# Routing of the first 24 token tiles placed in the attention's last sequence, 76 expert tiles, inputs fetched six tiles ahead

## The edit

The routing becomes shared code for both parts. Part 0's logits, softmax, choice, ranking, places, owners and weights are called in ticks of the attention's last sequence and of the drain behind it, with the scatters of its first five token tiles; part 1's stay in the expert stage, ahead of the shared jobs on VectorE. The tiles go from 51 + 27 to 50 + 26, the shared jobs run in the order 0 to 15, the first six tile inputs are asked for at the start and later ones six ahead in the queue's order, and the last normalisation has two buffers.

```diff
-PART_TILES = [3 * n * 128 // SLOT + NE for n in PART_TOKENS]
+PART_TILES = [(3 * n * 128 + NE * (SLOT - 1)) // SLOT for n in PART_TOKENS]
 ...
 attention:
+    FLIP_SOON_AT = {16: (0, 0), 17: (0, 1), 18: (1, 0), 19: (1, 1)}
+    LOGITS_AT = {16: range(0, 16), 18: range(16, 20), 20: range(20, 24)}
+    SCATTER_AT = {4: (0, 3), 11: (3, 5)}
 ...
+            def logits(l):
+                if l == 16:
+                    pe.wait_ge(R.loaded, 16 * 3)
+                    pe.wait_ge(max_done, max_base(NQ - 1) + MAX_COUNT[3])
+                last_turned = {16: (NB - 3, (1, 1)), 18: (NB - 2, (0, 1)), 20: (NB - 2, (1, 1))}[l]
+                pe.wait_ge(side_free, SIDE_JOB["flip", last_turned] + 1)
+                logits_pe(nc, R, S, XT, LOGITS_AT[l])
 ...  TensorE
+                if b == NB - 1 and l in LOGITS_AT:
+                    logits(l)
+                if (b, l) == (NB - 1, 24):
+                    rank_pe(nc, pe, R, S)
+                if (b, l) == (NB, 5):
+                    pe.wait_ge(R.pos_ready, 1)
+                    turn_weights_pe(nc, pe, R, S, ident)
 ...  ScalarE
+                if (b, l) == (NB - 1, 21):
+                    exponentials_act(nc, act, R, S)
+                if (b, l) == (NB, 5):
+                    keep_weights_act(nc, act, R, S)
 ...  GpSimd
+                if b == NB and l in SCATTER_AT:
+                    pool.wait_ge(R.index_ready, 1)
+                    scatter_pool(nc, R, XN, slots, SCATTER_ORDER[slice(*SCATTER_AT[l])])
 ...  VectorE
+                if (b, l) == (NB - 1, 20):
+                    dve.wait_ge(R.loaded, 16 * 3)
+                    dve.wait_ge(R.count_ready, 5)
+                    dve.wait_ge(R.logits_ready, 1)
+                    dve.wait_ge(lo_ready, NQ * 2)
+                    steps.prepare()
+                if (b, l) == (NB - 1, 21):
+                    steps.softmax()
+                    steps.choose_three()
+                    steps.order_chosen()
+                if (b, l) == (NB - 1, 25):
+                    steps.places()
+                    steps.owners()
+                if (b, l) == (NB, 3):
+                    steps.weights()
 ...
 experts:
+    AHEAD = 2
+    SENT_BEFORE = 5
-    JOBS = [("shared", n) for n in (0, 1, 2, 3, 12, 4, 5, 13, 6, 7, 14, 8, 9, 15, 10, 11)]
+    JOBS = [("shared", n) for n in range(SHARED)]
 ...  DMA queue
-            for r in range(RING):
+            for r in range(RING + AHEAD):
                 fetch(r)
 ...
-                for t in COMBINE_BEHIND.get(r - 2, []):
+                for t in COMBINE_BEHIND.get(r - 4, []):
 ...
-                if r + RING < ROUTED:
-                    fetch(r + RING)
+                if r + RING + AHEAD < ROUTED:
+                    fetch(r + RING + AHEAD)
 ...  TensorE
+            logits_pe(nc, R, S, XT, range(S.n))
 ...
-                if i == 1:
-                    rank(1)
-                if i == 2:
-                    turn_weights(1)
+                if i == 3:
+                    rank_pe(nc, pe, R, S)
+                if i == 4:
+                    turn_weights_pe(nc, pe, R, S, ident)
+                if i == 7:
                     pe.wait_ge(cwT_ready, 2)
 ...  GpSimd
-            for n in range(SHARED):
-                if n in (0, OWN):
-                    pool.wait_ge(index_ready, 1 if n == 0 else 2)
-                for t in pair(n):
-                    ...
+            scatter_pool(nc, R, XN, xs, [t for n in range(OWN) for t in pair(n)][SENT_BEFORE:])
+            pool.wait_ge(R.index_ready, 2)
+            scatter_pool(nc, R, XN, xs, [t for n in range(OWN, SHARED) for t in pair(n)])
 ...  VectorE
-            for part in range(PARTS):
-                softmax(part)
-                choose_three(part)
-                places(part)
-                owners(part)
-            for part in range(PARTS):
-                weights(part)
+            routing = RoutingSteps(nc, dve, R, S)
+            routing.prepare()
+            routing.softmax()
+            routing.choose_three()
+            routing.order_chosen()
+            routing.places()
+            routing.owners()
+            routing.weights()
             dve.wait_ge(experts_loaded, 16 * NE)
```

More of the change, by code:

```diff
@@ L25, with part_of, tokens_of @@
 PART_TOKENS = (24, 8)
-PART_TILES = [3 * n * 128 // SLOT + NE for n in PART_TOKENS]
+PART_TILES = [(3 * n * 128 + NE * (SLOT - 1)) // SLOT for n in PART_TOKENS]
+FIRST_TILE = [sum(PART_TILES[:part]) for part in range(PARTS)]
+FIRST_TOKENS = [sum(PART_TOKENS[:part]) for part in range(PARTS)]
+ROUTED = sum(PART_TILES)
+NT = TOK // 128
+PAIR = 256
+SHARED = TOK // PAIR
+OWN = PART_TOKENS[0] // 2
+LARGEST = PART_TOKENS[0] * 128 // SLOT
+def part_of(r):
+    return 1 if r >= FIRST_TILE[1] else 0
+def tokens_of(part):
+    return slice(FIRST_TOKENS[part], FIRST_TOKENS[part] + PART_TOKENS[part])
@@ new lines, in tiles_of, with pair, __init__ @@
+def tiles_of(part):
+    return slice(FIRST_TILE[part], FIRST_TILE[part] + PART_TILES[part])
+def pair(n):
+    first = 8 * (n // 4) + n % 4
+    return first, first + 4
+class Routing:
+    def __init__(self, sb, sem):
+        self.rw = sb("r_rw", [128, 2, 16])
+        self.rb = sb("r_rb", [128, 16])
+        self.pads = sb("r_pads", [128, 9])
+        self.upper = sb("r_upper", [128, 128], BF16)
+        self.ones = sb("r_ones", [128, 128], BF16)
+        self.steps = sb("r_steps", [128, LARGEST])
+        self.tiles = sb("r_tiles", [128, PART_TILES[0]])
+        self.rows = sb("r_rows", [16, 1])
+        self.sel = sb("r_sel", [128, NT, 16], BF16)
+        self.cwT = sb("r_cwT", [128, NCH, 128])
+        self.need = sb("r_need", [128, 16])
+        self.incl = sb("r_incl", [128, 16])
+        self.base = sb("r_base", [128, 16])
+        self.ones_row = sb("r_ones_row", [128, 16])
+        self.slot = sb("r_slot", [128, 3, NT])
+        self.index = sb("r_index", [128, 3, NT], mybir.dt.uint32)
+        self.weight = sb("r_weight", [128, 3, NT])
+        self.expert = sb("r_expert", [128, ROUTED])
+        self.expert_int = sb("r_expert_int", [128, ROUTED], mybir.dt.int32)
+        self.is_expert = sb("r_is_expert", [16, ROUTED])
+        self.spare = sb("r_spare", [128, 4])
+        self.loaded = sem("r_loaded")
+        self.const_ready = sem("r_const_ready")
+        self.count_ready = sem("r_count_ready")
+        self.fresh = sem("r_fresh")
+        self.logits_ready = sem("r_logits_ready")
+        self.route = sem("r_route")
+        self.exp_ready = sem("r_exp_ready")
+        self.exp_wanted = sem("r_exp_wanted")
+        self.sel_ready = sem("r_sel_ready")
+        self.cw_ready = sem("r_cw_ready")
+        self.cw_turned = sem("r_cw_turned")
+        self.cwT_ready = sem("r_cwT_ready")
+        self.weight_ready = sem("r_weight_ready")
+        self.ranked = sem("r_ranked")
+        self.pos_ready = sem("r_pos_ready")
+        self.index_ready = sem("r_index_ready")
+        self.expert_ready = sem("r_expert_ready")
+        self.sent = [sem(f"r_sent{n}") for n in range(SHARED)]
+        self.steps_done = 0
@@ new lines, with __init__ @@
+class RoutingScratch:
+    def __init__(self, part, take, P, raw, rank, count, turned):
+        n = PART_TOKENS[part]
+        self.part, self.n = part, n
+        self.logits = take(n * 16).rearrange("p (t e) -> p t e", e=16)
+        self.expd = take(n * 15).rearrange("p (t e) -> p t e", e=15)
+        both = take(max(n * 48, PART_TILES[part] * NE))
+        self.probs = both[:, 0:n * 24].rearrange("p (t e) -> p t e", e=24)
+        self.rest = both[:, n * 24:n * 48].rearrange("p (t e) -> p t e", e=24)
+        self.best = take(n * 8).rearrange("p (t e) -> p t e", e=8)
+        self.chosen = take(n * 8).rearrange("p (t e) -> p t e", e=8)
+        self.cw = take(n * 32).rearrange("p (t e) -> p t e", e=32)
+        self.count_row = take(n * 16)
+        self.count = self.count_row.rearrange("p (t e) -> p t e", e=16)
+        self.restart_row = take(n * 16)
+        self.restart = self.restart_row.rearrange("p (t e) -> p t e", e=16)
+        self.ordinal = take(n * 16).rearrange("p (t e) -> p t e", e=16)
+        self.pos = take(n * 16).rearrange("p (t e) -> p t e", e=16)
+        self.term = self.logits
+        self.ended = both[:, 0:PART_TILES[part] * NE].rearrange("p (k e) -> p k e", e=NE)
+        self.over = take(16 * LARGEST).rearrange("p (e s) -> p e s", s=LARGEST)
+        self.top = take(n)
+        self.total = take(n)
+        bank, at = raw
+        self.raw_at = P[:, bank, at:at + n * 16]
+        self.raw = self.raw_at.rearrange("p (t e) -> p t e", e=16)
+        bank, at = rank
+        self.rank_at = P[:, bank, at:at + n * 16]
+        self.rank = self.rank_at.rearrange("p (t e) -> p t e", e=16)
+        bank, at = count
+        self.counted = P[:, bank, at:at + 16]
+        self.turned = [P[:, bank, at:at + width] for bank, at, width in turned]
@@ new lines, in logits_pe, with rank_pe @@
+def logits_pe(nc, R, S, XT, tiles):
+    first = FIRST_TOKENS[S.part]
```

(260 more changed lines are left out.)

237 lines of the change are left out of this document (47 added, 190 removed).

## The computation

```python
xt = x.reshape(n, d)
shared = relu(xt @ sW1 + sb1) @ sW2 + sb2
probs = softmax(xt @ router_W + router_b)
top_p, top_i = top_k(probs, 3)
cw = zeros((n, 15)).at[arange(n)[:, None], top_i].set(top_p)
h = relu(einsum('nd,edh->neh', xt, eW1) + eb1)
ye = einsum('neh,ehd->ned', h, eW2) + eb2
out = shared + einsum('ned,ne->nd', ye, cw)
x = layernorm(x + out)
```

## Where the time went without the edit

| what | us |
|---|---|
| median of 3 runs | 2559.42 |
| range of the runs | 2551.68 to 2568.48 |
| the profiled execution's own time | 2559.14 |
| its span in the profile | 2557.3 |
| busy, of the span: TensorE, VectorE, ScalarE, GpSimd | 2040.2, 1578.7, 1179.6, 1327.5 |

### Profiler output for the unedited kernel

One profiled execution on the slowest core, in us unless ns is written; L12 is line 12 of the kernel. 1 busy time (PEld: TensorE's weight loads), 2 busy tenths in 40 slices (PEclk: granted clock), 3 DMA queues, 4 the chain that ended last, 5 costly groups with the idle time before them and its releaser, 6 DMA issues. The chain is left out here.

```text
span 2557.3 us, 29780 instructions
## 1 busy us (share of the span) xinstructions
PE 2040.2 (80%) x8723; PEld 1152.6 (45%) x8740; DVE 1578.7 (62%) x3319; ACT 1179.6 (46%) x1869; POOL 1327.5 (52%) x1222
## 2 busy tenths in 40 slices
PE   6879797979797976688667889878785797999782
PEld 2324242424242422277523435434353665777661
DVE  2989888988898889636636555555541511222563
ACT  4565656565656563277414554545552012333220
POOL 1888888888888888566412232222311175000753
PEclk9999999999999989989868999999898698999996
DMA  5240404040404030010033444333420424333652
GB/s 201 86 155 27 163 20 155 26 161 21 153 28 158 23 154 19 23 62 17 31 62 63 85 73 80 71 57 66 80 36 12 160 104 143 121 120 121 204 182 86
DMA packets 100268, 230.65 MB, mean 90 GB/s; under 512 B 28352, under 2 KB 45520, under 8 KB 91536
## 3 DMA queue, kind: packets, MB, share of 16 engines
q1 hardware_dynamic: 81872, 190.57, 23.2%
q0 software_dynamic: 13824, 37.77, 6.5%
q10 hardware_dynamic: 4416, 0.53, 0.2%
HBM read 152.92 MB, written 71.04 MB: 88 GB/s over the span
## 5 line engine op out<-in xcount | busy, mean ns | idle before, releaser
L612 POOL TENSOR_TENSOR m_dbu<-m_u,m_bc 128x512 f32<-128x512 f32 x512 | 637.1, 1274 | 4.5 <-POOL m_u L606 3.4
L391 PE MATMUL P<-m_g,ident 128*128 128x512 f32 x1024 | 519.7, 641 | 145.5 <-DVE m_g L690 143.8
L518 ACT ACTIVATE P<-m_z,a_neg 128x512 f32<-128x512 f32 x512 | 336.3, 683 | 341.8 <-DVE m_g L690 186.6
L391 PEld LDWEIGHTS P<-m_g,ident 128*128 128x128 f32 x1024 | 190.1, 198 | 447.1 <-DVE m_g L690 257.2
L1460 ACT ACTIVATE a_pT<-P 128x512 f32<-128x512 f32 (+1 forms) x416 | 217.2, 562 | 199.3 <-PE P L1376 68.4
L690 DVE TENSOR_TENSOR m_g<-P,m_bc 128x512 f32<-128x512 f32 x384 | 257.8, 671 | 13.9 <-PE P L391 13.8
L681 DVE TENSOR_TENSOR_SCAN P<-P,m_dbu 128x512 f32<-128x512 f32 x192 | 228.7, 1218 | 42.3 <-ACT P L518 27.9
L681 DVE TENSOR_TENSOR_SCAN P<-P,m_state,m_dbu 128x512 f32<-128x512 f32 x192 | 239.5, 1278 | 20.7 <-POOL m_dbu L612 14.5
L2147 POOL DMA_INDIRECT e_late<-e_ys,e_index x96 | 95.9, 999 | 269.4 <-DMA e_ys<-e_y 238.5
L592 POOL TENSOR_TENSOR m_g<-m_h,m_bc 128x512 f32<-128x512 f32 x128 | 164.2, 1283 | 114.1 <-PE P L391 64.3
L1347 PE MATMUL P<-a_ks,a_qs 96*128 96x512 bf16 (+3 forms) x384 | 132.1, 351 | 86.7 <-DVE a_mx L1655 27.2
(11 more groups left out here) (281 smaller groups left out, 3640.1 us busy)
## 6 DMA issues: line engine op xcount, KB each, us to landing
m_bc<-bc_scratch SPq DMA_DIRECT2D x64, 1024.0 KB, 6.8
e_xin<-e_xs SPq DMA_DIRECT2D x78, 256.0 KB, 2.8
e_ys<-e_y SPq DMA_DIRECT2D x78, 256.0 KB, 2.0
e_xs<-m_blank SPq DMA_DIRECT2D x8, 1632.0 KB, 14.2
a_scratch<-a_parts SPq DMA_DIRECT2D x16, 768.0 KB, 3.5
a_qs<-a_scratch SPq DMA_DIRECT2D x96, 128.0 KB, 5.4
a_ks<-a_scratch POOLq DMA_DIRECT2D x96, 128.0 KB, 5.2
e_wts<-in_e_w SPq DMA_DIRECT2D x16, 512.0 KB, 10.0
```

The costliest lines, as they stand in the source:

```text
L391: nc.tensor.matmul(P[:, Y[dt % 2], :], ident[:, :], g[:, r, :], start=(q == 0 and r == 0), stop=(q == 3 and r == 3)).then_inc(summed, 1)
L518: nc.scalar.activation(P[:, r, :], delta[half][:, dt, :], ACT.Exp, scale=a_neg[:, dt, q * 4 + r:q * 4 + r + 1]).then_inc(dA_ready, 1)
L612: nc.gpsimd.tensor_tensor(dbu[:, r, :], du[half][:, dt, :], bc[:, q * 4 + r, :], ALU.mult).then_inc(dbu_ready, 1)
```

## Forecast, written ahead of the run

It took part 0's routing, then GpSimd's 72 scatters, to bind the expert stage's start. Earlier first tile -45, fewer tiles -9, fetch -22 and attention +15 summed to -61 us: 2498 us, range 2465 to 2530.

## Timing with the edit

Change in run time: -3.7%.

The changed kernel takes 2462.09 us (median of 4 runs, 2460.35 to 2470.57); beside them the kernel before took 2557.68 us. The ratio is 0.9628, with a 95% interval of 0.9589 to 0.9668: 95.6 us less.

The account below looks back on a forecast made before the run.

Parts of the forecast that it names:

- the fetch six ahead: Tile inputs land 3.3 us after issue; asking six ahead hides most: 12 us over part 0, an estimated 10 at the end.
- the terms of the sum: Earlier first tile -45, two tiles fewer -9, earlier input fetch -22, work added to the attention +15: -61 us.
- The first tile was to come 45 us earlier: Expert stage: with logits, routing chain and fifteen scatters moved out, the first routed tile starts 40 to 50 us earlier, taken as 45.
- the sixteen shared jobs: Expert stage, TensorE: at about 5 us each they bind the start, beginning near 1992 and ending near 2080.
- a wait for part 1's routing on VectorE: Expert stage: the shared jobs include a wait for this routing; no separate size was given.
- The scatters that are left: Expert stage, GpSimd: the 57 left begin near 1978 and end near 2051, so they no longer bind.
- The attention would pay 15 us: Attention's last sequence: logits, ranking and transposes add about 13 us of work, 15 with waits.
- The way to a slower kernel: In-order queues block on routing results in the attention, the drain adds 50 us, eviction-paced shared jobs lose the early start: 2575 us.
- Two tiles fewer: Routed tiles on TensorE: at 4.4 us each, two fewer give 9 us.
- The gathers of part 1 at the end: After the last tile: these gathers stay, with no gain counted.

## Looking back

### Why the prediction was right in its direction and too small

The forecast was 2498 us, 61 less; the kernel took 2462 us, 95.6 less, 3 us below the range of 2465 to 2530. Two causes carry the outcome. With the inputs fetched four tiles ahead again, and all else changed, the kernel took 2515.35 us, so the fetch six ahead is worth 53.3; with the routing of part 0 put back into the expert stage and all else changed, it took 2503.05 us, so moving the routing is worth 41.0. With both undone it took 2546.68 us, 8.3 below the kernel before. Read from the profiled executions, from the attention's start on, the two are worth about 49 and 35 us. The mechanisms were the ones named; the terms of the sum were mis-sized. The fetch gave 21 to 31 us more than forecast and the first tile 19 more; against that the attention cost 7 more and the fewer tiles gave some 6 less.

- *The fetch six ahead was put at 22 us (12 over part 0, 10 at the end); it was worth 43 to 53.* This is the step that failed most. The forecast gave no working for the 12 us; they are about what TensorE's idle share gives (6.1 of 100 us, some 13 over 50 tiles). That share was no measure of what could be gained: with inputs waiting, a tile went from 4.4 us to 3.89, 12% and not 6, since the turning and the first layer behind a late input also took longer in the records (0.66 and 1.97 us against 0.44 and 1.73). The rows to go by were those of a tile that did not wait, 0.44 + 1.73 + 1.73 = 3.9 us, which the chain of the kernel before shows in several places (below); 50 tiles times 0.5 is the 25 to 29 us that the traces give for part 0. In part 1 the fetch gave 18 to 20 us and not 10. The Trainium skill's page "Perfetto Trace Analysis", under "Identifying the Most-Contended Engine", warns that the matmul busy share is no good measure of how near TensorE is to its limit. This trace agrees in so far: 94% busy left 12%. The page's reason, that pipelined instructions look smaller in a trace, is not what was seen here, where the records behind a late input were longer.
- *The first tile was to come 45 us earlier in the expert stage; it came 63.9 earlier* (84.2 us after the stage's start instead of 148.1). The forecast let the sixteen shared jobs begin 14 us after the stage and take 88 us (1992 to 2080, against a stage beginning at 1978), with a wait for part 1's routing on VectorE. They began 7 us after the stage and took 77, from 1998.5 to 2075.8. There was no such wait to speak of: VectorE ended part 1's routing at 2025.6, when TensorE had come to the fifth job, and TensorE waited 1.4 us. The forecast also left out the loads of the constants: in the kernel before they held TensorE's first logits until 1986.76, 9 us; now the router's own are loaded in the attention, and the others no longer stand ahead of the logits. With the routing alone put back the first tile came at 139.0 us, so 9 of the 63.9 are the loads and 55 the routing.
- *The scatters that are left would not bind: right.* The 57 end at 2064, the shared jobs at 2075.8. With the fifteen scatters of the drain put back to the head of the stage, the kernel took 2476.28 us and the first tile came at 96.4 us behind the last of 72 scatters.
- *The attention would pay 15 us; it paid 22.3.* The trace has 16.2 of it as logits on TensorE (12.41 + 1.86 + 1.91 us), ScalarE standing without an instruction for 13.45 us in the first of them. Part of that is the clock, which the forecast did not ask for: the first 64 logit matmuls ran for the most part at a granted clock of 0.50 and took 0.19 us each, the 32 later ones at 1.00 took 0.12. At 0.12 the 64 would have taken some 7.5 us (an estimate), 5 less. Another 4.4 us lie at the end, where VectorE's in-order list has the reciprocal of the last head group behind the routing's steps: from the copy of that group's sums to the sending of its inverses went 3.8 us before and 8.2 after. These shares are read from the two traces; no run took the logits alone out. The way to a slower kernel that the forecast named, engines blocked on routing results and a drain 50 us longer, did not come: from that copy to the end of the attention went 49.1 us against 43.9.
- *Two tiles fewer were put at 9 us; they gave about 3, in part 0.* With the fetch and the routing undone, but 76 tiles, part 0 took 237.2 us against 240.6, and part 1 145.7 against 143.5. In part 1 the tiles run beside 72 gathers, which GpSimd issues 1.25 us apart, and combines on VectorE that wait for them; that this is why a tile fewer did not shorten the stretch is not shown.
- *The gathers of part 1 at the end would stay: right*, 47.3 us before and 47.4 after.
- 8.5 us of the profiled difference lie ahead of the attention, where the change does next to nothing. Traces of four other kernels with the same code there begin the attention between 1269.0 and 1274.8 us, so part of it at least is the spread of single executions. What the change has of it stays open.

The second buffer of the last normalisation was not run alone; with both causes undone it is within the 8.3 us left, together with the tiles and the loads. In the trace of that kernel the first tile came 9.1 us earlier in the stage than before the change, which the loads account for, so little can be left for the buffer.

The chain of the kernel before, with a tile that came late and one that did not (start us, us, what; L1988 turns, L2013 is the first layer, L2030 the second):

```profile
2183.47 0.66 PE P L1988 x4
...
2184.24 1.97 PE P L2013 x8
...
2187.93 0.44 PE P L1988 x4
2188.37 1.73 PE P L2013 x8
2190.10 1.73 PE P L2030 x8
```

The Trainium skill's page "Trainium Kernel Development and Optimization", under "Best Practices", asks for double buffers so that DMA overlaps compute. Here there were four input buffers and four outputs before and after; what was missing was an order of issue that used them, and this case shows 43 to 53 us for it.

### What to carry to other kernels

A ring of buffers does not hide a load by itself; it matters when the load is issued. Here a load that stood behind a store on the same in-order queue waited for that store's producer, though its slot had been read two tiles earlier in TensorE's list; with the same four buffers and the load two tiles ahead of that, the wait was gone. Size what a late input costs by the pace of a tile that did not wait, taken from the same trace, times the number of tiles, and not by the engine's idle share. Work moved into an earlier stage is paid there on the engine that is short: count its instructions at the clock that the engine may be given there, and what stands behind it in every other engine's list.

### What the runs showed of the hardware

TensorE may be busy throughout and still be granted the lower clock. In the attention's last sequence 64 logit matmuls of 16 columns took 12.41 us, 0.19 us each. TensorE had run scores and values before them and had waited 1.89 us for ScalarE shortly ahead. In their first 1.2 us the granted clock was still 1.00 (the 2.4 GHz level), and from 1897.6 it was 0.50, the 1.2 GHz level; between 1900 and 1910 the engine was busy for 10.00 of 10 us. It stayed at 0.50 until 1912, while scores and values ran again, and was 1.00 from 1914. The next 16 logit matmuls took 1.86 us, 0.12 each, and the clock stayed at 1.00. So the trace shows the lower clock in a busy engine; whether the wait or the kind of matmul brought it down is not separated. In the kernel before, all 128 logit matmuls ran in one row at the head of the expert stage, behind 9.91 us without work: 27.49 us, 0.21 each, busy throughout, and the clock did not rise from 0.50. The stretch of the kernel before (us, busy times, and behind them the clock):

```profile
1980.00:2020.00 40.00, 29.15 (x134) 28.27 (x135) 12.15 (x91) 0.50 (x1) 0.00 (x0) 0.50 0.71 222
```

TensorE's timeline of the kernel after (start us, us, engine, line, what), and the stretches with the clock:

```profile
1894.54 0.39 PE L1701 MATMUL P<-a_qs,a_ks 99*128 99x512 bf16 x1 [1.89 <-ACT a_pT L1803]
1894.77 0.60 PE L1656 MATMUL P<-ident,XN 128*128 128x128 f32 x4
1895.21 12.41 PE L145 MATMUL P<-r_rw,XT 128*128 128x16 f32 x64
1907.55 1.91 PE L1740 MATMUL P<-a_pT,a_vpad 128*17 128x512 f32 x8
...
1915.57 1.86 PE L145 MATMUL P<-r_rw,XT 128*128 128x16 f32 x16
```

```profile
1900.00:1910.00 10.00, 10.00 (x46) 7.95 (x47) 0.00 (x0) 0.00 (x0) 2.36 (x1) 0.50 0.01 1
1910.00:1920.00 10.00, 9.61 (x58) 4.62 (x57) 0.00 (x0) 6.38 (x13) 0.00 (x0) 0.82 0.00 1
1920.00:1930.00 10.00, 9.99 (x102) 6.36 (x100) 4.04 (x12) 6.40 (x15) 0.00 (x0) 1.00 0.01 2
```

ScalarE stood still meanwhile, as its timeline shows:

```profile
1896.03 0.56 ACT L1841 COPY XT<-P 128x512 f32<-128x512 f32 x1
1910.04 2.07 ACT L1803 ACTIVATE a_pT<-P 128x512 f32<-128x512 f32 x4 [13.45 <-PE P L1701]
```
